# Value pairs issued ahead of the weights third, with a narrower wait for the value eviction

## The diff under test

In the second stack SyncE issues the 16 pair transfers of a step before the weights third of the step, not after it. In both stacks the two pair transfers that read the previous tile's slot are issued first and counted on a semaphore of their own. ScalarE's eviction of the values of step s, which overwrites the slot of step s-2, waits for that semaphore of step s-1 and for the other 14 transfers of step s-2, where it waited for all 16 of both steps. TensorE's product of probabilities and values waits for both semaphores of its step.

```diff
--- before.py
+++ after.py
@@ -51,7 +51,8 @@
 THIRDS = 3
 WQ = 3 * INNER // THIRDS
 VP_SLOTS = 3
-PAIRS = 16 * 4 * WPT
+PREVIOUS = 16 * 2
+PAIRS = 16 * 4 * WPT - PREVIOUS
 RSQ_OPS, NORM_OPS = 4, 5
 MASKED = -1e30
 NVEC = 9
@@ -260,11 +261,15 @@
         qks_in = sem("qks_in")
         wstaged = [sem("wstaged_%d" % i) for i in range(2)]
         vp_sem = [sem("vp%d" % i) for i in range(VP_SLOTS)]
+        prev_sem = [sem("vp_previous%d" % i) for i in range(VP_SLOTS)]
 
         PE, A, V, G, SP = nc.tensor, nc.scalar, nc.vector, nc.gpsimd, nc.sync
 
         def vp_count(s):
             return PAIRS * (s // VP_SLOTS + 1)
+
+        def prev_count(s):
+            return PREVIOUS * (s // VP_SLOTS + 1)
 
         def halves(tensor, at, n):
 
@@ -534,6 +539,7 @@
             if q == 0:
                 pe_warm(s, 3)
                 PE.wait_ge(vp_sem[s % VP_SLOTS], vp_count(s))
+                PE.wait_ge(prev_sem[s % VP_SLOTS], prev_count(s))
                 PE.wait_ge(S["pT_ev"], 2 * s + 2)
                 if s > STACKS[stack_of(s)][0]:
                     PE.wait_ge(S["stream"], stream_after(s - 1))
@@ -691,9 +697,10 @@
         def act_v(s, c):
             A.wait_ge(S["qkv_mm"], NCH * s + QKC + c + 1)
             if c == 0:
-                for before in (s - 2, s - 1):
-                    if before >= 0:
-                        A.wait_ge(vp_sem[before % VP_SLOTS], vp_count(before))
+                if s >= 2:
+                    A.wait_ge(vp_sem[(s - 2) % VP_SLOTS], vp_count(s - 2))
+                if s >= 1:
+                    A.wait_ge(prev_sem[(s - 1) % VP_SLOTS], prev_count(s - 1))
             A.activation(
                 m["v"][:, s % 2, :, 256 * c:256 * c + 256].rearrange("p a (i e) -> p i a e", e=DH),
                 proj_ps[c % 2].rearrange("p (i a e) -> p i a e", a=2, e=DH), ACT.Copy).then_inc(S["v_ev"], 1)
@@ -1096,16 +1103,17 @@
             t = STEPS[s][1]
             SP.wait_ge(S["v_ev"], 2 * s + 2)
             wait(SP, S["o_mm"], 2 * (s - VP_SLOTS + 1))
-            for par in range(2):
-                for half in range(2):
-                    for w in range(WPT):
-                        slot, src_w = s % 2, w if half else w - 1
-                        if src_w < 0:
-                            slot, src_w = ((s - 1) % 2, WPT - 1) if t else (slot, 0)
-                        at = 64 * par + 32 * half
-                        SP.dma_start(m["vp"][at:at + WIN, s % VP_SLOTS, w, :],
-                                     m["v"][WIN * src_w:WIN * src_w + WIN, slot, par, :])\
-                            .then_inc(vp_sem[s % VP_SLOTS], 16)
+            parts = [(par, half, w) for par in range(2) for half in range(2) for w in range(WPT)]
+            first = [part for part in parts if part[1:] == (0, 0)]
+            for par, half, w in first + [part for part in parts if part[1:] != (0, 0)]:
+                slot, src_w = s % 2, w if half else w - 1
+                if src_w < 0:
+                    slot, src_w = ((s - 1) % 2, WPT - 1) if t else (slot, 0)
+                at = 64 * par + 32 * half
+                landed = prev_sem if (half, w) == (0, 0) else vp_sem
+                SP.dma_start(m["vp"][at:at + WIN, s % VP_SLOTS, w, :],
+                             m["v"][WIN * src_w:WIN * src_w + WIN, slot, par, :])\
+                    .then_inc(landed[s % VP_SLOTS], 16)
 
         def sp_third(s):
             k = third_at(s)
@@ -1128,8 +1136,8 @@
                     on(step + 2, sp_coming)
             else:
                 for step in range(first - 2, end - 2):
+                    on(step + 2, sp_pairs)
                     on(step + 2, sp_third)
-                    on(step + 2, sp_pairs)
                     on(step + 2, sp_coming)
```

## The computation

```python
# DIM=128, DEPTH=6, HEADS=16, DIM_HEAD=64, WINDOW=32, INNER=1024; x is (4, 512, 128)
def local_attention(q, k, v):
    b, h, n, d = q.shape
    w = WINDOW
    nw = n // w
    bq = q.reshape(b, h, nw, w, d)
    bk = k.reshape(b, h, nw, w, d)
    bv = v.reshape(b, h, nw, w, d)
    def look(t):   # each window with the one before it
        p = jnp.pad(t, ((0, 0), (0, 0), (1, 0), (0, 0), (0, 0)))
        return jnp.concatenate([p[:, :, :nw], p[:, :, 1:]], axis=3)
    bk2, bv2 = (look(bk), look(bv))
    ...
    attn = jax.nn.softmax(sim, -1)
    out = jnp.einsum('bhwij,bhwje->bhwie', attn, bv2)
    return out.reshape(b, h, n, d)

def attn_layer(x, Wqkv, qs, ksc, Wo):
    qkv = x @ Wqkv          # (n, 128) @ (128, 3072)
    ...                     # l2norm, scale, rotary, local_attention
    return out @ Wo

for i in range(DEPTH):
    x = attn_layer(shift_tokens(x), Wqkv[i], q_scale[i], k_scale[i], Wo[i]) + x
    x = ffn_layer(shift_tokens(x), ln_g[i], ln_b[i], W1[i], b1[i], W2[i], b2[i]) + x
```

## Where the time went without the edit

| | |
|---|---|
| time, median of 3 runs | 990.24 us (987.84 to 993.51) |
| the profiled execution: time | 992.12 us |
| its span, slowest core (core 1) | 990.2 us |
| spans of the cores | 980.1 to 990.2 us |
| granted clock, mean by core | 0.968 to 0.978 |
| busy on core 1 | PE 89%, DVE 75%, ACT 68%, POOL 64%, PEld 66% |
| value pair transfers | 672 issues on SPq, 64.0 KB each, 2.0 us to landing |
| weights thirds | 36 issues on SPq, 512.0 KB each, 4.7 us to landing |

### One profiled run, no edit

How to read it: one execution, slowest core, us unless ns; L and a number is a source line. 1 busy time by engine, 2 the same in 40 slices (tenths; PEclk the granted TensorE clock), 3 DMA queues, 4 the chain that set the end, 5 groups by cost and what they waited for, 6 DMA issues and landing times. The chain is left out here.

```text
span 990.2 us, 35747 instructions; the slowest of 8 cores (980.1 to 990.2 us)
## 1 busy us (share of the span) xinstructions
PE 877.6 (89%) x14606; PEld 650.3 (66%) x14606; DVE 740.5 (75%) x1256; ACT 671.7 (68%) x1237; POOL 631.4 (64%) x544
## 2 busy tenths in 40 slices
PE   8768999999999999997899775799989989899987
PEld 3246787777878778786643222577767777677765
DVE  4768999999898998985127995578767777677742
ACT  3347888888888888886337542476777677667854
POOL 2279688787778788783402772667777777677530
PEclk9979999999999999999899998799999999999999
DMA  8423443433424424435010000225434343442320
GB/s 241 120 64 77 99 96 78 129 90 99 111 74 115 125 61 117 116 75 148 2 64 1 1 0 0 66 52 127 103 89 121 81 124 69 119 97 66 85 69 9
DMA packets 61064, 83.67 MB, mean 84 GB/s; under 512 B 14820, under 2 KB 32104, under 8 KB 60776
## 3 DMA queue, kind: packets, MB, share of 16 engines
q1 hardware_dynamic: 60904, 81.40, 32.3%
HBM read 37.11 MB, written 0.20 MB: 38 GB/s over the span
## 5 line engine op out<-in xcount | busy, mean ns | idle before, releaser
L847 DVE TENSOR_TENSOR rot_products<-psum,rot_scaled 128x1024 f32<-128x1024 f32 x168 | 203.5, 1211 | 64.1 <-issue 39.9
L1019 POOL TENSOR_TENSOR qk_rows<-rot_products 128x512 f32<-128x512 f32 x168 | 215.2, 1285 | 49.0 <-DVE rot_products L847 49.0
L1027 POOL TENSOR_TENSOR qk_rows<-qk_rows,rnorm 128x512 f32<-128x512 f32 x168 | 173.3, 1059 | 48.3 <-DVE rnorm L874 48.3
L455 PE MATMUL psum<-wqkv_hi,xs_hi 128*128 128x512 f32 x252 | 119.8, 476 | 22.1 <-DVE rot_products L847 9.3
L689 ACT ACTIVATE squares<-psum 128x512 f32<-128x512 f32 x168 | 100.2, 596 | 52.0 <-PE psum L459 47.3
L1008 POOL TENSOR_TENSOR probs<-probs,rden 128x512 f32<-128x512 f32 x84 | 95.7, 1149 | 43.6 <-DVE rden L899 43.6
L545 PEld LDWEIGHTS psum<-probs_t,v_pairs 64*64 64x64 f32 x5376 | 90.6, 136 | 42.3 <-issue 42.2
L482 PE MATMUL psum<-ident,qk_rows 128*128 128x128 f32 x672 | 100.8, 284 | 14.5 <-POOL qk_rows L1027 12.1
L854 DVE TENSOR_REDUCE sumsq<-squares 128x8 f32<-128x512 f32 x168 | 112.5, 677 | 0.9
L545 PE MATMUL psum<-probs_t,v_pairs 64*64 64x32 f32 x5376 | 101.9, 222 | 7.9 <-issue 4.7
L459 PE MATMUL psum<-wqkv_hi,xs_lo 128*128 128x512 f32 x252 | 103.7, 411 | 0.1
(11 more groups left out here) (155 smaller groups left out, 1710.3 us busy)
## 6 DMA issues: line engine op xcount, KB each, us to landing
v_pairs<-v_rows SPq DMA_DIRECT2D x672, 64.0 KB, 2.0
wqkv_staged<-in_Wqkv SPq DMA_DIRECT2D x36, 512.0 KB, 4.7
wo<-in_Wo SPq DMA_DIRECT2D x12, 512.0 KB, 5.1
w<-in_W SPq DMA_DIRECT2D x12, 341.0 KB, 3.7
w<-in_W SPq DMA_DIRECT2D x12, 128.0 KB
mb_bc_pick<-in_mb_bc_pick SPq DMA_DIRECT2D x1, 1024.0 KB, 5.4
qk_scale<-in_qk_scale SPq DMA_DIRECT2D x1, 768.0 KB, 12.1
gla_v_w<-in_gla_v_w SPq DMA_DIRECT2D x1, 512.0 KB, 5.2
```

Source lines behind the costliest of these rows:

```text
L455: PE.matmul(bank_c, xh, hi, start=True, stop=False)
L847: V.tensor_tensor(m["mm"][:, c % 2, :, :].rearrange("p a (h e) -> p a h e", e=DH), ps, cos_sin, ALU.mult)\
L1019: G.tensor_tensor(m["qk"][:, s % 2, c * CH:(c + 1) * CH].rearrange(half, a=2, e=DH // 2), cos, sin[:, :, ::-1, :], ALU.add).then_inc(S["ad ...
L1027: G.tensor_tensor(part, part, m["rn"][:, s % 2, HC * c:HC * c + HC].unsqueeze(2).to_broadcast([P, HC, DH]), ALU.mult).then_inc(S["rot_done ...
```

## On the chip

New time over old: 0.9959, so close to no change.

The changed kernel took 986.32 us (median of 9 runs), the kernel before 990.57 us (median of 9, the 3 of above among them). The ratio is 0.9959 with a 95% interval of 0.994 to 0.9979: 4.1 us less, between 2.1 and 5.9 us. One of the nine runs of the changed kernel (1034.19 us) fell in a slower state, in which the cores of one die show a lower granted clock, and the ratio leaves it out. The profiled execution took 989.44 us; its slowest core is now core 6 (span 987.6 us), and core 1, whose rows stand above, has a span of 983.7 us (990.2 before).

The account below looks back on a forecast made before the run. It took the second stack's value evictions, waiting for 16 pair transfers issued in order over 12.17 us, as the limit. TensorE's 5.7 us less about 0.5 us for x_stream gave 990.2 - 5.2 = 985.0 us, range 980.0 to 990.0.

Parts of the forecast that it names:

- the wait ends twice over: Second stack: pairs no longer queue behind the weights third, and the value eviction wants only two transfers, issued first; no separate sizes.
- What the first stack gives: First stack: it shows no wait of value evictions for pairs, so the new wait gives nothing there.
- The sum: Whole kernel: TensorE's 5.7 us counted as gain, about 0.5 us taken off: 990.2 - 5.2 = 985.0 us.
- TensorE's 5.7 us of waits for the key evictions: Second stack: key evictions behind the stalled value eviction hold TensorE's transposes of the probabilities, 5.7 us in 7 steps.
- 0.5 us for VectorE's `x_stream` write: Second stack: about 0.5 us taken off the gain, since the next stream eviction is held by VectorE's x_stream write.
- ScalarE's 8.4 us: Second stack: ScalarE's value evictions wait for all 16 pair transfers to land, 8.4 us in 7 steps; not all comes back.
- the prediction's bound for that step: Second stack, the step shown: at most 0.66 us won, as the next stream eviction waits for the x_stream write.
- The way to slower: Second stack: weights third 1 us late for VectorE's conversion in 6 of 13 steps, about 996 us; slower had chance 0.05.
- The chances: Whole kernel: faster by over 0.5% 0.52, within 0.5% 0.43, slower 0.05.

## Review

### Why the prediction was right, and what its sum left out

- **The main cause.** The change won 4.1 us (ratio 0.9959, 0.994 to 0.9979), in the main because ScalarE's value evictions no longer wait for the pair transfers. In the kernel before, that wait was 4.1 to 9.5 us in each core, and it lay on a closed loop: pairs, value eviction, stream eviction, GpSimd's conversion of a weights third, SyncE's load of the next third, pairs again, 19.30 us a round. After the change it is gone in all 8 cores and such a step lasts 18.71 us. In the 14 steps from the fourth to the last stream eviction of the second stack, the steps with the wait were together 4.0 us longer than that (mean over the cores). A pair queue of 18 issues in place of 16 made the old kernel's wait 8.4 us longer and these 14 steps 8.5 us longer; the same queue in the changed kernel left them at 264.3 us (264.0 with 16 issues).

- **A second cause, which the prediction didn't name.** The 14 steps gained 4.6 us in the mean over the cores, and 1.3 us of that is one step in which TensorE stood still for 0.65 to 1.40 us before a projection matmul in all 8 cores, with nothing in the profile that it waited for. With only the new order in place the stop stayed (1.12 to 1.94 us); with only the narrower wait in place it was gone from that matmul, though two cores stopped at another one of the same step (0.81 and 1.36 us). Why it comes and goes with the code of the wait is open. The other steps without a wait went the other way by 0.6 us.

- **That the wait ends twice over.** The prediction said that the pairs leave the shadow of the third and that the eviction needs only two of them. Each was enough by itself: with the new order alone the ratio was 0.996 (0.993 to 0.9989), with the narrower wait alone 0.9908 (0.9876 to 0.994), and neither left any wait for the pairs. As to the wait the two parts don't add up. In the 14 steps the narrower wait alone is 1.7 us better (263.2 against 265.0), by the stop of TensorE.

- **A ready transfer behind one that waits.** The third waited on SyncE for GpSimd's conversion, and the pairs behind it were ready 3.5 us earlier: in the kernel before, the second value eviction ended at 759.69 (759.07 plus 0.62), the pairs began at 763.21. The Trainium skill says, in "DMA: Bandwidth & Descriptors", section "Anatomy of one DMA — SWDGE (gpsimd) path", that any semaphore wait happens on the issuing sequencer before dispatch, the DMA engines themselves wait for none. The trace agrees: the third started 0.03 us after the conversion ended at 762.75, and the pairs right behind it. In the second stack of core 1 SyncE waited 78.8 us in 11 steps for that conversion before the change, and never after it. With the pairs ahead of the third, they start at 759.46, 0.02 us after the second value eviction ends (758.83 plus 0.61).

- **What the first stack gives.** The prediction said that the change gives nothing there, as no value eviction waits for pairs. That holds for seven cores; core 3 waited once, for 1.3 us. The first stream eviction of the second stack starts at 604.7 us before and 605.6 us after, so no gain shows there.

- **The sum.** It counted TensorE's 5.7 us of waits for the key evictions in core 1, the slowest, and took off 0.5 us for VectorE's `x_stream` write, the next thing to bind: 5.2 us, 985.0 us. Measured were 4.1 us and 986.32 us, inside the range of 980 to 990. The 5.7 us was the right measure for that core: its seven steps with the wait were together 5.8 us longer than 18.71 us, and in each of the eight cores the two figures agree within 0.4 us (1.2 to 6.0 us of TensorE's wait, 1.5 to 5.8 us of step time). The 0.5 us was not needed, as the `x_stream` limit is already in the 5.7 us: it is what separates them from ScalarE's 8.4 us. After the change ScalarE waits about 0.44 us for `x_stream` in every step (6.8 us in 15 steps, where it was 3.6 us in 8), so a stall of 1.01 us had made its step only 0.59 us longer (19.30 against 18.71 us); the prediction's bound for that step was 0.66 us. Two things the sum left out: over the cores the wait is worth 4.0 us in the mean, not the 5.8 us of core 1, and the stop of TensorE gave another 1.3 us. They pull in opposite directions, so that the sum comes within 1.3 us of the measured time is in part luck.

- **Whole kernel and stretch.** The 14 steps alone gained 5.2 us in the median of the cores (4.6 us in the mean) of one execution each, more than the 4.1 us of the timed runs, but within their interval (2.1 to 5.9 us). Before the second stack the spans of single cores differ by several us from one execution to another; one execution of each kernel can't tell whether 1 us was lost there, and that stays open.

- **The way to slower.** A weights third that comes too late was the risk. With the order alone it was loaded at 753.74 and used by VectorE at 768.69; even behind 18 issues the load started at 764.40, landed 4.2 us later and was used at 778.87.

- **The chances.** 0.52 stood on a gain of over 0.5% and 0.43 on less. The measured gain is 0.41%, on the lesser side, but its interval (0.21% to 0.6%) reaches over the line between them.

### What to carry to other kernels

When an instruction waits for a set of transfers, ask which of them touch the slot that it overwrites, and what stands ahead of them in the issuing engine's list; a transfer whose data is ready must not stand behind one that waits for another engine. When a stall is taken away, find a step of the same kernel that has none, and price each stalled step by what it is longer than that one: here 19.30 against 18.71 us, 0.59 us for a stall of 1.01 us, since the next wait (0.44 us) comes back. A stall that is lengthened is paid at full rate (8.4 us gave 8.5 us), as that slack is used up already; the same stall gives back less when it is removed (6.9 us of wait, 4.0 us of step time, mean over the cores). Do this for all cores and for each step: the slowest core's figure (5.8 us) was above the mean, and one step of the 14 had changed by a stop of TensorE that ending the wait alone did not remove.

### What the hardware showed that I had not expected

The pair transfers cost their time in the issue, not in the transfer. SyncE needs 11 to 12 us for 16 of them, about 0.73 us each, where the single third of 512 KB takes 0.33 us to issue when the queue has been idle. Each pair transfer is 64 KB and lands 2.0 us after its issue. The Trainium skill, "DMA: Bandwidth & Descriptors", section "Issuing engines are not separate DMA queues", calls the sequencer's time to start a DMA "usually small relative to the DMA itself"; for these transfers the rows differ: 0.73 us of issue against 2.0 us to landing, one after the other on one engine, so that sixteen issues (11.67 us) take far longer than the 2.0 us and set when the last one lands. Two halves of 32 KB in place of one transfer of 64 KB land in 1.9 us, and 18 issues with two such splits take 12.8 to 13.5 us.
